# Attention with a scanned decay: three VectorE operands moved to PSUM, two tiles in one bank, one job bank fewer

### What does this kernel compute?

```python
scores = einsum('bhqd,bhkd->bhqk', q, k) / sqrt(dk)
sc = softmax(where(dam, scores, NEG)) * src_mask * dam
dist = sqrt(clip((sum(sc) - cumsum(sc)) * |i - j|, 0))          # suffix sums of the first softmax
te = clip(exp(dist * -softplus(gammas)), 1e-05, 1e5)             # the decay
scores = scores * te                                             # "logits"
att = softmax(where(src_mask & dam, scores, NEG)) @ v
x = layernorm(query + att @ oW.T + ob)                           # then, in layers 0 and 2:
x = layernorm(x + relu(x @ w1.T + b1) @ w2.T + b2)
```

### What does the change do?

Three operands of VectorE instructions are placed in PSUM: the scan's mask (as bytes), the last exponential of the decay (`psE`, one buffer for all tiles) and the second maximum. For their banks, `psO` becomes the same bank as `psT`, and the jobs have three banks where they had four. With that come new waits (the transposes wait for the attention product of the tile before, the last decay exponential waits for the logits of the tile before) and a new order: `weighted` comes right behind `logitsT` on TensorE, `probs` stands early in ScalarE's step, and the attention division follows in the same step on VectorE.

```diff
--- before.py
+++ after.py
@@ -21,6 +21,7 @@
 AX_X = mybir.AxisListType.X
 F32 = mybir.dt.float32
 BF16 = mybir.dt.bfloat16
+U8 = mybir.dt.uint8
 
 P = 128
 B, S, D, H, DFF, L = 128, 64, 128, 8, 512, 3
@@ -32,6 +33,7 @@
 BB = BT * TB
 HP = H // 2
 VW = 2 * DK + 2
+KEEP_COLS = 2 * H * S // 4
 FC = DFF // P
 STEPS = L * TB
 NEG = -1e32
@@ -61,7 +63,7 @@
 }
 NORMED = ("proj", "ff2")
 ORDER = [job for part in sorted(SCHEDULE) for job in SCHEDULE[part]]
-JOB_BANKS = 4
+JOB_BANKS = 3
 
 
 def spread_banks():
@@ -192,7 +194,9 @@
 
         psS = [stack.enter_context(nc.psum_tensor(f"psS{n}", [P, TOK], F32)) for n in range(2)]
         psT = stack.enter_context(nc.psum_tensor("psT", [P, TOK], F32))
-        psO = stack.enter_context(nc.psum_tensor("psO", [P, TOK], F32))
+        psO = psT
+        psE = stack.enter_context(nc.psum_tensor("psE", [P, TOK], F32))
+        psK = stack.enter_context(nc.psum_tensor("psK", [P, TOK], F32))
         psJ = [stack.enter_context(nc.psum_tensor(f"psJ{n}", [P, TOK], F32)) for n in range(JOB_BANKS)]
 
 
@@ -201,6 +205,7 @@
         mask_bias = sb("mask_bias", [P, L, H * S], BF16)
         causal_bias = sb("causal_bias", [P, 2, H * S], BF16)
         keep = sb("keep", [P, 2, H * S])
+        keep_bytes = sb("keep_bytes", [P, 2, H * S], U8)
         decay = sb("decay", [P, L, H * S])
         kWT = sb("kWT", [P, L, D])
         vWT = sb("vWT", [P, L, D])
@@ -227,7 +232,6 @@
         neg1 = sb("neg1", [P, TB, H])
         den1 = sb("den1", [P, TB, H])
         rden1 = sb("rden1", [P, TB, H])
-        neg2 = sb("neg2", [P, TB, H])
         rden2 = sb("rden2", [P, TB, HP, 2])
         att = sb("att", [P, L, TB, D])
         attT = sb("attT", [P, TOK])
@@ -303,6 +307,10 @@
         affine_done = sem("affine_done")
         stored = sem("stored")
 
+        keep_ps = psK[:, 0:KEEP_COLS]
+        keep_at = keep_ps.bitcast(U8).rearrange("p (m k) -> p m k", m=2)
+        neg2 = psK[:, KEEP_COLS:KEEP_COLS + TB * H].rearrange("p (t h) -> p t h", t=TB)
+
         x_groups = (ctx, x)
 
         def first(i, c):
@@ -423,14 +431,13 @@
 
             def logitsT(i, layer, c, t):
                 n = tile_no(i, layer, c, t)
-                after(pe, probs_done, n)
+                after(pe, att_done, n)
                 pe.wait_ge(shift2_done, n + 1)
                 transposes(psT, [W[t][:, g * P:(g + 1) * P] for g in range(HP)], logitsT_ready)
 
             def weighted(i, layer, c, t):
 
                 n = tile_no(i, layer, c, t)
-                after(pe, att_done, n)
                 if t == 0:
                     pe.wait_ge(done["value"], job_count(i, "value", layer, c) * BT * 2)
                 pe.wait_ge(probs_done, n + 1)
@@ -504,13 +511,13 @@
                         job(i, *one)
 
             def step(i, r):
+                stage(i, r, 3, logitsT)
                 jobs(i, PARTS * r)
-                stage(i, r, 3, logitsT)
+                stage(i, r, 3, weighted)
                 jobs(i, PARTS * r + 1)
                 stage(i, r, -1, scores)
                 stage(i, r, 0, causal)
                 jobs(i, PARTS * r + 2)
-                stage(i, r, 3, weighted)
 
             rounds(pe, step)
 
@@ -576,7 +583,8 @@
             def decays(i, layer, c, t):
                 n = tile_no(i, layer, c, t)
                 act.wait_ge(root_done, n + 1)
-                nc.scalar.activation(W[t][:], W[t][:], ACT.Exp, scale=-1.0).then_inc(te_done, 1)
+                after(act, logits_done, n)
+                nc.scalar.activation(psE[:], W[t][:], ACT.Exp, scale=-1.0).then_inc(te_done, 1)
 
             def probs(i, layer, c, t):
                 n = tile_no(i, layer, c, t)
@@ -653,13 +661,13 @@
 
             def step(i, r):
                 stage(i, r, 2, roots)
+                stage(i, r, 3, probs)
                 stage(i, r, 1, keep_raw)
                 jobs(i, PARTS * r)
                 stage(i, r, 2, decays)
                 norms(i, PARTS * r)
                 jobs(i, PARTS * r + 1)
                 norms(i, PARTS * r + 1)
-                stage(i, r, 3, probs)
                 stage(i, r, 0, exp1)
                 jobs(i, PARTS * r + 2)
                 stage(i, r, 1, logs)
@@ -708,6 +716,8 @@
             zero(2)
             assert count[0] == SETUP_DVE, count[0]
             dve.wait_ge(setup_pool, KEEP_DONE)
+            setup(nc.vector.tensor_copy(keep_bytes[:], keep[:]))
+            setup(nc.vector.tensor_copy(keep_ps, keep_bytes[:].rearrange("p m k -> p (m k)").bitcast(F32)))
 
             def over(n, k):
 
@@ -731,7 +741,7 @@
                 n = tile_no(i, layer, c, t)
                 dve.wait_ge(exp1_done, n + 1)
                 after(dve, logitsT_ready, n + 1 - TB)
-                nc.vector.tensor_tensor_scan(W[t][:, ::-1], E[t][:, 1:H * S + 1][:, ::-1], keep[:, BMASK[layer]][:, ::-1],
+                nc.vector.tensor_tensor_scan(W[t][:, ::-1], E[t][:, 1:H * S + 1][:, ::-1], keep_at[:, BMASK[layer]][:, ::-1],
                                              0.0, ALU.add, ALU.mult).then_inc(scan_done, 1)
 
             def den1_of(i, layer, c, t):
@@ -748,7 +758,7 @@
                 n = tile_no(i, layer, c, t)
                 dve.wait_ge(te_done, n + 1)
                 dve.wait_ge(raw_done, n + 1)
-                nc.vector.scalar_tensor_tensor(W[t][:], W[t][:], TE_MIN, raw[t][:], ALU.max, ALU.mult).then_inc(logits_done, 1)
+                nc.vector.scalar_tensor_tensor(W[t][:], psE[:], TE_MIN, raw[t][:], ALU.max, ALU.mult).then_inc(logits_done, 1)
 
             def max2(i, layer, c, t):
                 dve.wait_ge(logits_done, tile_no(i, layer, c, t) + 1)
@@ -826,11 +836,11 @@
                 stage(i, r, 0, shift1)
                 stage(i, r, 1, rden1_of)
                 norms(i, PARTS * r, 2, scale)
-                stage(i, r, 4, rden2_of)
+                stage(i, r, 3, rden2_of)
                 norms(i, PARTS * r + 1, 2, scale)
                 norms(i, PARTS * r, 2, affine)
                 norms(i, PARTS * r + 1, 2, affine)
-                stage(i, r, 4, attend)
+                stage(i, r, 3, attend)
                 stage(i, r, 2, logits)
                 stage(i, r, 2, max2)
                 stage(i, r, 2, shift2)
```

### What did one profiled run look like?

The page is one execution under the profiler, slowest core; times in us unless marked ns, Lnnn a source line. Parts: engine busy times, 40 slices in busy tenths (PEclk is TensorE's granted clock), DMA queues, the critical chain, the costliest instruction groups (busy, mean ns, idle before and its releaser), DMA issues.

```text
span 1362.6 us, 23447 instructions
## 1 busy us (share of the span) xinstructions
PE 1163.5 (85%) x6618; PEld 567.5 (42%) x6618; DVE 1230.8 (90%) x2105; ACT 1019.9 (75%) x1835; POOL 882.3 (65%) x993
## 2 busy tenths in 40 slices
PE   3676899899888989889899989889998988998866
PEld 2333344444444444444444434444444444444423
DVE  5868989999999999999999999999999999989661
ACT  1657778787888778787788878787887878778652
POOL 4846766766666767667676776667676677667350
PEclk7789899998999999998999999999999999899976
DMA  5000000000000000000010000000000000000000
GB/s 119 9 16 24 17 17 24 22 9 23 23 23 15 27 20 8 31 16 23 15 30 16 15 23 15 23 20 26 15 15 25 13 24 24 24 16 16 3 14 8
DMA packets 25112, 28.89 MB, mean 21 GB/s; under 512 B 10564, under 2 KB 12532, under 8 KB 25076
## 3 DMA queue, kind: packets, MB, share of 16 engines
q1 hardware_dynamic: 20424, 26.89, 7.3%
q10 hardware_dynamic: 4652, 1.57, 0.6%
HBM read 10.87 MB, written 4.98 MB: 12 GB/s over the span
## 4 chain that ended last, share of the span: by engine, by line
DVE 41%; PE 24%; issue 15%; ACT 9%; POOL 5%; DMA 4%; SPq 1%; DVEq 1%; POOLq 0%; ACTq 0%
DVE W L751 11%; DVE W L734 9%; DVE neg L755 6%; PE psJ L491 5%; DVE neg L719 4%; POOL tree L905 4%; DVE E L726 4%; PE psS L413 3%; DMA xT<-in_x 3%; PE psJ L482 3%; ACT vx L605 2%; DVE normed L784 2%; PE psO L439 2%; PE psT L380 2%; PE psJ L456 2%
## 5 line engine op out<-in xcount | busy, mean ns | idle before, releaser
L913 POOL TENSOR_TENSOR W<-W,decay 128x512 f32<-128x512 f32 x192 | 243.7, 1269 | 226.4 <-DVE W L734 226.4
L905 POOL TENSOR_TENSOR tree<-E 128x256 f32<-128x256 f32 x192 | 205.0, 1068 | 122.4 <-ACT E L557 122.2
L734 DVE TENSOR_TENSOR_SCAN W<-E,keep 128x512 f32<-128x512 f32 x192 | 261.5, 1362 | 5.2 <-ACT E L557 5.2
L751 DVE SCALAR_TENSOR_TENSOR W<-W,raw 128x512 f32<-128x512 f32 x192 | 229.0, 1192 | 21.3 <-ACT W L579 21.1
L905 POOL TENSOR_TENSOR tree<-tree 128x128 f32<-128x128 f32 (+1 forms) x384 | 225.3, 587 | 30.1
L920 POOL TENSOR_TENSOR W<-W,rden 128x512 f32<-128x512 f32 x192 | 203.1, 1058 | 50.1 <-DVE rden L744 47.5
L413 PE MATMUL psS<-kx,kh 128*64 128x512 f32 x768 | 216.4, 643 | 0.0
L439 PEld LDWEIGHTS psO<-vx,PT 128*64 128x64 f32 x3072 | 160.1, 142 | 115.3 <-issue 98.0
L557 ACT ACTIVATE E<-E 128x512 f32<-128x512 f32 x192 | 120.6, 628 | 102.6 <-DVE E L726 102.4
L380 PE MATMUL psT<-identf,W 128*128 128x128 f32 x768 | 126.7, 290 | 71.7 <-DVE W L759 71.7
L439 PE MATMUL psO<-vx,PT 128*64 128x34 f32 x3072 | 181.9, 231 | 5.3 <-ACT PT L585 2.7
(11 more groups left out here) (86 smaller groups left out, 1673.0 us busy)
## 6 DMA issues: line engine op xcount, KB each, us to landing
kx<-kh SPq DMA_DIRECT2D x384, 32.0 KB, 1.9
xT<-in_ctx SPq DMA_DIRECT2D x16, 256.0 KB, 2.7
xT<-in_x SPq DMA_DIRECT2D x16, 256.0 KB, 2.6
out<-outT SPq DMA_DIRECT2D x16, 256.0 KB, 2.0
skew<-hidden ACTq DMA_DIRECT2D x1, 768.0 KB
hT<-skew ACTq DMA_DIRECT2D x2, 384.0 KB, 5.6
kx<-in_L_xattn_w SPq DMA_DIRECT2D x1, 512.0 KB, 4.3
w1T<-in_L_xattn_w SPq DMA_DIRECT2D x1, 512.0 KB, 5.4
```

Source lines behind the costliest of these rows:

```text
L734: nc.vector.tensor_tensor_scan(W[t][:, ::-1], E[t][:, 1:H * S + 1][:, ::-1], keep[:, BMASK[layer]][:, ::-1], 0.0, ALU.add, ALU.mult).then_ ...
L751: nc.vector.scalar_tensor_tensor(W[t][:], W[t][:], TE_MIN, raw[t][:], ALU.max, ALU.mult).then_inc(logits_done, 1)
L905: nc.gpsimd.tensor_tensor(tree[k][:], src[:, :, 0:half], src[:, :, half:2 * half], ALU.add).then_inc(tree_step, 1)
L913: nc.gpsimd.tensor_tensor(W[t][:], W[t][:], decay[:, layer], ALU.mult).then_inc(decay_done, 1)
```

### How fast was the old version?

| what | value |
|---|---|
| time, median of 3 | 1361.99 us (1359.85 to 1363.4) |
| the profiled execution, its own time | 1364.67 us |
| its span | 1362.6 us |
| VectorE (DVE) busy | 1230.8 us, 90% |
| TensorE (PE) busy | 1163.5 us, 85% |
| ScalarE (ACT) busy | 1019.9 us, 75% |
| GpSimd (POOL) busy | 882.3 us, 65% |

### What was expected?

VectorE was taken to bound the kernel at 6.33 us a tile; 0.77 less leaves TensorE's 5.96, plus 0.30 for unevenness 6.26, 0.41 less than before: 79 us, so 1283 us, 1240 to 1325 in 8 of 10 cases.

### Did it help?

Change in run time: +5.5%.

The changed kernel takes 1434.17 us (median of 4 runs, 1433.2 to 1435.79), where the kernel before takes 1360.92 us in the same session. The ratio is 1.0554, with a 95% interval of 1.0533 to 1.0576: it is slower by 5.5%. The prediction was 1283 us, faster.

The account below looks back on a forecast made before the run.

Parts of the forecast that it names:

- VectorE bounds the kernel and gets shorter by 0.77 us a tile, to 5.56 us: Logits instruction 0.50, second shift 0.12 and scan about 0.15 us less on VectorE: 0.77 us a tile, 148 us over 192.
- The 1.2 us are interference, probably from GpSimd: VectorE's logits instruction, reading two SBUF tensors, takes 1202 ns but can take 0.69 us; with `psE` 0.70 us expected.
- Three job banks make TensorE wait: On TensorE, three banks make some jobs wait for ScalarE; part of the 0.30 us a tile added.
- The loop of transposes, exponential, product and division, with uneven jobs and one bank fewer: TensorE won't be kept full: 0.30 us a tile added to its 5.96, giving 6.26 us a tile.
- The way to the other side: Job banks and shared bank cost TensorE and ScalarE over 0.8 us a step: 1387 us; slower by over 0.3%: 0.07.

### Why the kernel became slower where it was forecast faster

The main cause is the new order of the instructions, which came with the shared bank but costs about as much without it. With the decay exponential in PSUM, three job banks and a bank of its own for the attention output, the kernel took 1288.5 us in the old order and 1451.6 us in the new one. With all operands in SBUF and four job banks, shared bank and new order took 1469.7 us against 1359.5 us.

In the changed kernel the loss shows as VectorE's wait for the product with the values: 163.4 us of an 1100 us stretch, where it was 6.5 us before. The new order puts the transposes, the exponential of the probabilities, the product and the division of one tile into the same step. VectorE reaches the division in the middle of its step and finds the product not made, and its logits, second maximum and second shift, which the next transposes wait for, stand behind it.

Of the four moves, that of ScalarE's exponential is the one that first turned a quick kernel into a slow one. The change moved it from behind ScalarE's score copy, jobs and decay exponential to the second place of the step. There it must wait for TensorE's transposes, and what stands behind it on ScalarE waits too. With the decay exponential in PSUM, three job banks and the transposes at the head of TensorE's step, the kernel took 1293.0 us; with this one instruction moved ahead as well it took 1495.0 us. ScalarE's wait for the transposes rose from 7.4 to 259.9 us in 1100 us, VectorE's wait for the decay exponential from 20.1 to 165.7 us. The changed kernel has the first of these waits (197.0 us, 14.0 before the change) but not the second (20.5 us). So the 202 us were measured with product and division still in their old places, and how much of the changed kernel's loss is due to this one move is not shown.

The steps of the prediction, one by one:

- **VectorE bounds the kernel and gets shorter by 0.77 us a tile, to 5.56 us.** Right: 5.58 us was measured. The tile time beside it, 6.67 us, was read from 1100 us of which the last 100 already belong to the end of the launch (11 tiles, where 15 or 16 pass in each 100 us before). Without them the kernel before took 6.49 us a tile, VectorE 6.28 and TensorE 5.81, and the changed kernel 6.94 us with VectorE at 5.57. The logits instruction fell from 1202 to 683 ns, the second shift from 811 to 687 ns, the scan from 1356 to 1214 ns.
- **The 1.2 us are interference, probably from GpSimd.** The runs agree without proving who it is. With both large inputs in SBUF the scan took between 1216 and 1875 ns over the whole launch, with the mask in PSUM between 1207 and 1222 ns. GpSimd's first sum over 256 columns fell from 1050 to 744 ns. With only the decay exponential moved, the scan rose to 1475 ns: part of the delay went over to the instruction that still reads two SBUF tensors. The Trainium skill, "SBUF — State Buffer", section "SBUF: two separate sides", says that a VectorE instruction with two SBUF inputs and a GpSimd instruction that reads SBUF hold a shared port pair by turns, each for the whole instruction. By that rule, the trace agrees: the scan's durations spread where both inputs are in SBUF, and don't where one is in PSUM.
- **Three job banks make TensorE wait.** Not in the old order: with three banks and nothing else changed the kernel took 1361.0 us, ratio 1.0009 (0.9994 to 1.0025). In the new order they probably do, but no run separates it. With four banks, and mask and second maximum given back to SBUF for it, the changed kernel took 1417.7 us 16 us less, though VectorE had 62 us more of its own work in 1100 us. VectorE's wait for the product was 106.5 us there instead of 163.4.
- **The loop of transposes, exponential, product and division, with uneven jobs and one bank fewer, costs 0.30 us a tile over TensorE's 5.96 us.** This is the step that failed. The tile takes 6.96 us in the same stretch, so the term was 1.0 us (without the end of the launch, 6.94 us over 5.81, 1.1 us). The prediction named the loop, but priced it as a small unevenness of TensorE and did not follow the queues, in which one instruction that waits holds up the next tile's. VectorE's wait for the product makes 163.4 us over 158 tiles, 1.03 us a tile. The order alone costs 163 us with one operand in PSUM (1288.5 and 1451.6 us). That the kernel with one operand and the old order came within 6 us of the 1283 us forecast for three says nothing for the sum: it took 1000 us for 163 tiles, 6.13 us each, with VectorE busy for 5.83 and TensorE for 5.69 of them.
- **The way to the other side: three banks and the shared bank cost over 0.8 us a step, 1387 us.** The direction came true, the reason given did not. In the new order a kernel with the decay exponential alone in PSUM took 1451.6 us with a bank of its own for the attention output and three job banks, and 1417.7 us with the shared bank and four, so the shared bank's own wait is not the cost. By the code the shared bank has its part indirectly: the next transposes have to wait for the division, and the change pulled product and division forward for that. The old order with the shared bank was not run.

The moves of the order don't add up; each changes what the others cost. Starting from 1288.5 us:

| moved, each on top of the last | time, us |
|---|---|
| nothing (decay exponential in PSUM, three job banks) | 1288.5 |
| transposes to the head of TensorE's step | 1293.0 |
| exponential of the probabilities to the second place of ScalarE's step | 1495.0 |
| product right behind the first part's jobs on TensorE | 1681.5 |
| division in the same step on VectorE | 1451.6 |

Once the product is early, the division in the same step helps by 230 us, since TensorE no longer waits for the division of the tile before (173.7 us of the 1100). The price stays: the division waits in VectorE's queue for a product of the same step. The long waits, 5.6 to 7.7 us each and 89 us in all, come once per group, where ScalarE's eight copies of the values (3.15 us) start only after the early exponential and the product and two jobs need them. One such step took 13.5 us; with only the transposes early its counterpart took 709.42 - 700.97 = 8.5 us. In the second half of the 13.5 us TensorE's granted clock was 0.51, in the counterpart it was 1.00.

The shared bank and the new order alone, with every operand in SBUF and four job banks, took 1469.7 us against 1359.5 us, ratio 1.0802 (1.0765 to 1.084). So the changed kernel's 1434 us are a loss of about 110 us from the order, less some 35 us that the operands in PSUM bring net of the lost job bank.

What stays open: putting only ScalarE's exponential back in the changed kernel itself wasn't tried, nor was that exponential early with the transposes late, nor the price of the third job bank in the new order. All three operands in PSUM with the old order wasn't tried either: it would leave the jobs two banks, or put the attention output into the bank of mask and maximum. The Trainium skill, "PSUM — Partial Sum Buffer", section "PSUM bank collisions raise a hardware error", asks that two engines be kept apart by semaphores on one bank and group of 32 partitions, even at different columns, which speaks against the latter. No run here shows this.

### What carries over to other kernels?

When a change needs a new order, price the order by itself: for every engine, ask which instruction now stands in front of a wait, and which other tile's work stands behind it. VectorE was busy for 76% of the changed kernel and ScalarE for 70%, and still the steps got longer, because each waited in its queue for work of the same step. Moving one line of ScalarE's order cost 202 us where the other moves were not yet made, while the decay exponential in PSUM gave back 71 us with the old order. And ask what each scarce resource buys. The bank for the decay exponential was free in the old order, since the jobs did as well with three; the bank that forced the new order held only mask and second maximum.

### What did the runs show of the hardware?

- A scan of 128 by 512 fp32 with a byte mask in PSUM took 1214 ns, with hardly any spread (1207 to 1222 ns), so reading bytes there cost nothing over the quickest scan with an fp32 mask in SBUF (1216 ns in the kernel before).
- Interference moves. With one of three pairs of SBUF inputs taken away, the logits instruction fell by 524 ns and the second shift by 81 ns, but the scan rose by 119 ns, from 1356 to 1475 ns.
- TensorE's granted clock fell after it had stood idle. In the changed kernel's step with the value copies it went from 1.00 to 0.51 at about 778 us, after idle times of 2.69 and 0.39 us, and was back at 1.00 at 785 us; the product took 1.52 instead of 0.91 us. Between 200 and 1300 us the mean was 0.98 before and after the change, and 0.88 in the 1681.5 us kernel, where TensorE waited 173.7 us for divisions.
